# A four-layer conditioned transformer on eight cores: order of value tiles, negative rows and condition products

## The chip, the cores and the metric

The kernel runs on one Trainium2 chip, as one program on its 8 cores. Each core works alone: no core sends data to another. Each has TensorE (matrix products), VectorE, ScalarE and GpSimd, and SyncE (SP below), which only issues DMAs here. The metric is the device time of the slowest core in microseconds (us). A profile is of one execution, and the page and the answers are for core 1, its slowest, unless another core is named.

## The reference, cut to what matters

Two batches of 1024 tokens with 288 channels go through four layers, L0 to L3. All four have this form (L1 has affine norms, L1 and L2 another GELU, and L2 attends over heads within a token and not over tokens):

```
ada = silu(c) @ ada_w + ada_b                       # six rows of 288 a batch: the modulations
shift1, scale1, gate1, shift2, scale2, gate2 = split(ada, 6)
h = layernorm(x) * (1 + scale1) + shift1
q, k, v = h @ W_qkv + b                             # 16 heads of 18
x = x + gate1 * (softmax(q k^T / sqrt(18)) v @ W_proj + b)
h = layernorm(x) * (1 + scale2) + shift2
x = x + gate2 * (gelu(h @ W_fc1 + b) @ W_fc2 + b)   # hidden width 1152
```

Everything is float32.

## The kernel before, in words

**Tiling.** Four cores share a batch. Each computes all 1024 tokens (8 tiles of 128) in L0, L1 and L2, and only its own two tiles in the last layer, L3, where the keys and values still take all eight. The code numbers layers `l` from 0; `CROSS` is 2 and `LAST` is 3.

**Precision.** Float32 operands are split into a high part (rounded by ScalarE) and a low part (the rest, by VectorE), and a product is three or seven TensorE products over these parts. So behind each transpose stands a copy on ScalarE (`high_parts`) and a subtraction on VectorE (`low_parts`).

**Entry to attention (L0, L1, L3).** Query and key rows are computed in four chunks; their parts are stacked by SP's DMAs into `q_stack` and `k_stack` (in L3 `q_last`), 54 rows a head. Two more rows a head hold ones on the key side (loaded from `hT_x`) and, on the query side, the negative row maximum in two parts: so that the score product gives score minus maximum at once. The maxima come from units: a unit is two score products of 512 columns (`auxiliary`, line 1694), reduced by VectorE from PSUM (line 1297). The first pass needs 16 units in L0 and L1 and 8 in L3. Then comes the split: VectorE takes the negative maximum (line 1300), TensorE transposes it (line 1699), VectorE writes its two parts to `neg_parts` (lines 1307, 1309), and four small DMAs, on SP, put them into the query stack (line 678). Behind the split stand six spare units of the next pass (four in L3), and then the scores (line 1724), the exponential on ScalarE (line 1025) and the weighting of the values (line 1739), in 64 turns for L0 and L1 and 32 for L3. The list `first` in `aux_plan` holds the units and the split in order; `queries_and_keys` on TensorE weaves them with the chunks and the eight value tiles (`value_tile`, seven products of 288 columns, line 1453). ScalarE copies each value tile out of PSUM (line 991); a tile from the fifth on needs the bank of the fourth before it. GpSimd splits the weights of the hidden layer once the last value tile is computed, because they overwrite the weights it reads.

**SP's queue** is in order. At the entry of L0 and L1 it loads chunk 0, the ones rows, the negative rows of the first pass, then chunk 1. In L3 it loads chunk 0, the ones rows, chunks 2, 1 and 3, and then the negative rows.

**After attention.** The output is transposed and projected. VectorE adds the rows to x and normalises half of the tokens (`scales`, `apply_norm`, lines 1109 to 1150), TensorE transposes them (line 1439), and the hidden layer's first half begins, once all eight rows are added. Between the additions VectorE computes the low parts of the transposes, and then the norm of the second half, ahead of the hidden low parts in its queue (line 1362). The hidden products use two PSUM banks: the fifth needs the third's GELU, which needs the first low part (two buffers of `hid`).

**The condition** of the next layer (`condition(l + 1)`, 12 products in four column groups, line 1416, into bank 7) stands between the projections and these transposes, with six identity products (`keep_awake`, line 1426) behind it and six behind the transposes. ScalarE copies it out (`copy_mods`, line 905), SP sends it to memory and back to all partitions (lines 594, 596), and GpSimd finishes it (lines 740 to 748, four operations for L1, one for L2 and for L3). It is used a whole half hidden layer later.

## Time and profile before

| what | value |
|---|---|
| time, median of 2 runs | 994.13 us (994.11 to 994.15) |
| the profiled execution's own time | 996.21 us |
| its span, slowest core | 994.4 us, cores from 979.9 to 994.4 |
| granted TensorE clock, mean | 0.930 on core 1, 0.928 on core 0 |
| TensorE / VectorE / ScalarE / GpSimd busy | 88% / 67% / 50% / 21% |
| chain that ended last | TensorE 70%, VectorE 16%, DMA 5%, ScalarE 5% |

The chain is followed back from the last instruction, at each step to what released it, so its shares say where time would be saved first. A granted clock of 1 is TensorE at 2.4 GHz, 0.5 at 1.2 GHz. Timelines merge like instructions that follow each other; the last bracket of a row is the engine's idle time before it and what ended that.

### The profile page before, as it was taken

The page shows a single profiled execution, that of the slowest core. Times are in us where ns is not written, and L with a number is a line of the kernel's source. Part 1 is how long each engine was busy: PE and PEld are TensorE (multiplying, and loading weights), DVE is VectorE, ACT ScalarE, POOL GpSimd, SP SyncE. Part 2 cuts the span into 40 slices and gives each one's busy share as a digit, 9 for nine tenths or more (in the row PEclk, how much of TensorE's full clock was granted, in tenths as well). Part 3 has the DMA queues.
Part 4 walks back from the last instruction along what each step waited for, and adds up shares of the span by engine and source line. Part 5 has one row for each costly group of instructions (what it writes and reads, how often), then busy time and mean ns, then how long its engine had stood idle before and what let it go on. Part 6 is the DMA issues. An engine that isn't in the chain of part 4 may idle for free.

```text
span 994.4 us, 14554 instructions; the slowest of 8 cores (979.9 to 994.4 us)
## 1 busy us (share of the span) xinstructions
PE 871.4 (88%) x5760; PEld 546.3 (55%) x5760; DVE 664.7 (67%) x1088; ACT 499.1 (50%) x926; POOL 207.2 (21%) x210
## 2 busy tenths in 40 slices
PE   1778999999879988899999988999788999865967
PEld 1544333333568865433333356887677888752437
DVE  4786999993482888699999448374624746836822
ACT  1314778778442621477778855242044236221753
POOL 2125124000020020512500000003387000326500
PEclk9997999999989998599999999999589999985998
DMA  7223320000510011332000044103435100153000
GB/s 184 63 83 98 100 64 21 1 1 2 139 52 1 17 51 49 100 97 64 20 2 2 1 117 85 12 1 73 96 92 133 67 1 1 57 124 99 21 1 13
DMA packets 20323, 54.81 MB, mean 55 GB/s; under 512 B 4530, under 2 KB 8916, under 8 KB 20255
## 3 DMA queue, kind: packets, MB, share of 16 engines
q1 hardware_dynamic: 15103, 38.44, 15.1%
q0 software_dynamic: 5152, 15.44, 5.7%
q8 instruction: 46, 0.75, 0.3%
q14 instruction: 22, 0.18, 0.1%
HBM read 32.96 MB, written 0.34 MB: 33 GB/s over the span
## 4 chain that ended last, share of the span: by engine, by line
PE 70%; DVE 16%; DMA 5%; ACT 5%; SPq 2%; issue 1%; DVEq 0%; ACTq 0%
PE ps L1453 18%; PE ps L1739 13%; PE ps L1724 12%; PE ps L1694 8%; DVE maxima L1297 4%; ACT prob L1025 3%; PE ps L1826 3%; PE ps L1828 3%; PE ps L1827 3%; PE ps L1439 2%; PE ps L1613 2%; DVE H L1143 1%; DVE cross_neg L1188 1%; PE ps L1703 1%; DMA k_stack<-low 1%
## 5 line engine op out<-in xcount | busy, mean ns | idle before, releaser
L1297 DVE TENSOR_REDUCE maxima<-ps 128x2 f32<-128x1024 f32 x288 | 340.4, 1221 | 61.4 <-PE ps L1694 57.9
L1025 ACT ACTIVATE prob<-ps 128x512 f32<-128x512 f32 x576 | 301.3, 610 | 107.0 <-PE ps L1724 104.0
L1739 PE MATMUL ps<-prob,V 128*32 128x512 f32 (+1 forms) x1280 | 160.8, 575 | 3.9 <-ACT prob L1025 2.7
L1724 PE MATMUL ps<-q_stack,k_stack 56*128 56x512 f32 x512 | 149.1, 476 | 3.2 <-ACT prob L1025 3.2
L1724 PEld LDWEIGHTS ps<-q_stack,k_stack 56*128 56x128 f32 x512 | 69.1, 189 | 120.6 <-ACT prob L1025 102.2
L1694 PE MATMUL ps<-k_stack,q_stack 54*128 54x512 f32 x512 | 112.1, 475 | 14.1 <-DVE maxima L1297 10.5
L1694 PEld LDWEIGHTS ps<-k_stack,q_stack 54*128 54x128 f32 x512 | 50.4, 194 | 62.4 <-DVE maxima L1297 40.8
L1044 ACT ACTIVATE hid<-ps 128x512 f32<-128x512 f32 (+1 forms) x63 | 35.7, 567 | 89.3 <-PE ps L1453 77.8
L1826 PE MATMUL ps<-w_hi,hid_hi 128*128 128x288 f32 x234 | 71.3, 305 | 0.0
L1828 PE MATMUL ps<-w_lo,hid_hi 128*128 128x288 f32 x234 | 69.0, 295 | 0.0
L1827 PE MATMUL ps<-w_hi,hid_lo 128*128 128x288 f32 x234 | 69.0, 295 | 0.0
L1362 DVE TENSOR_TENSOR hid_lo<-hid,hid_hi 128x512 fp32r<-128x512 f32 (+1 forms) x63 | 40.8, 652 | 35.7 <-ACT hid_hi L1049 35.6
L1453 PE MATMUL ps<-hT_hi,w_hi 128*128 128x512 f32 (+1 forms) x126 | 50.5, 400 | 12.8 <-ACT hid L1044 7.5
L1439 PE MATMUL ps<-ident,H 128*128 128x128 f32 (+1 forms) x228 | 35.2, 316 | 27.0 <-DVE H L1150 27.0
L820 POOL TENSOR_TENSOR raw<-raw,mods 128x864 f32<-128x864 f32 (+3 forms) x24 | 37.2, 1551 | 89.4 <-DMA k_stack<-low 79.8
L1243 DVE TENSOR_TENSOR x<-x,ps 128x288 f32<-128x288 f32 x50 | 21.9, 452 | 49.0 <-PE ps L1829 41.5
L1739 PEld LDWEIGHTS ps<-prob,V 128*32 128x32 f32 x1280 | 25.5, 109 | 47.1 <-ACT prob L1025 31.1
L1453 PE MATMUL ps<-hT_lo,w_hi 128*128 128x512 f32 (+1 forms) x126 | 48.9, 388 | 0.0
L1453 PE MATMUL ps<-hT_hi,w_lo 128*128 128x512 f32 (+1 forms) x126 | 48.8, 387 | 0.0
L1315 DVE RECIPROCAL inv_den<-ps 128x16 f32<-128x16 f32 (+1 forms) x20 | 4.9, 247 | 65.4 <-PE ps L1703 65.3
L1439 PEld LDWEIGHTS ps<-ident,H 128*128 128x128 f32 (+1 forms) x228 | 31.0, 159 | 31.4 <-DVE H L1150 29.8
L718 POOL TENSOR_TENSOR w_lo<-raw,w_hi 128x768 fp32r<-128x768 f32 (+1 forms) x24 | 46.1, 1922 | 2.0
(188 smaller groups left out, 1453.4 us busy)
## 6 DMA issues: line engine op xcount, KB each, us to landing
ada_tile<-ada_w SPq DMA_DIRECT2D x3, 1944.0 KB
raw<-w_fc POOLq DMA_DIRECT2D x12, 432.0 KB, 4.0
raw<-w_fc POOLq DMA_DIRECT2D x12, 384.0 KB, 3.9
raw<-w_qkv SPq DMA_DIRECT2D x8, 432.0 KB, 11.4
q_stack<-high SPq DMA_DIRECT2D x24, 144.0 KB
k_stack<-high SPq DMA_DIRECT2D x24, 144.0 KB
mods<-mods_scratch SPq DMA_DIRECT2D x3, 864.0 KB, 4.4
raw<-w_fc_x POOLq DMA_DIRECT2D x8, 220.5 KB, 3.3
```

Of the source, the lines that this page charges most:

```text
L718: nc.gpsimd.tensor_tensor(lo, src, hi.bitcast(F32), ALU.subtract).then_inc(pool_chain, 1)
L1025: nc.scalar.activation(prob[:, turn % 2, k], ps[:, score_bank(l, u)], ACT.Exp, scale=ATTN_SCALE).then_inc(exp_done, 1)
L1297: nc.vector.reduce_max(dst, ps[:, bank:bank + 2], AX_X).then_inc(aux_free, 1)
L1362: nc.vector.tensor_tensor(hid_lo[:, i % FC, 0:width], hid[:, i % 2, 0:width], hid_hi[:, i % FC, 0:width].bitcast(F32), ALU.subtract).then_ ...
L1439: ins = nc.tensor.transpose(dst, src, ident[:])
L1453: ins = nc.tensor.matmul(dst, s, m, start=(n == 0), stop=(n == len(stationary) - 1))
L1694: ins = nc.tensor.matmul(ps[:, bank + h % 2], q_of(l, h, TERMS, slice(t * P, (t + 1) * P)), k_of(h, TERMS, slice(half * HALF, (half + 1) * ...
L1724: ins = nc.tensor.matmul(ps[:, score_bank(l, u), j * width:(j + 1) * width], k_of(head, SROWS, slice(kc * P, (kc + 1) * P)), q_of(l, head, ...
L1739: ins = nc.tensor.matmul(ps[TILE_HEADS * j:TILE_HEADS * (j + 1), 7, 0:width], V[:, kc, head * VW:head * VW + TILE_HEADS], prob[:, turn % 2 ...
L1826: nc.tensor.matmul(bank, hid_hi[:, c, cols], w2_hi[:, c], start=(c == 0), stop=False)
L1827: nc.tensor.matmul(bank, hid_lo[:, c, cols], w2_hi[:, c], start=False, stop=False)
L1828: nc.tensor.matmul(bank, hid_hi[:, c, cols], w2_lo[:, c], start=False, stop=False)
```

## The change

Four edits. In L0 and L1 value tiles 4 to 7 are woven behind the units ahead of the split, and behind each of the six spare units stand two identity products. Of the first pass's four negative rows, two (L0, L1) or all four (L3) are issued by ScalarE, just ahead of its first exponential. In L3 the ones rows are issued behind chunk 2 instead of chunk 0. And the condition products of the next layer go behind the transposes of the second norm's first half, its copy on ScalarE behind their high parts, without identity products; only the second hidden product waits for the copy.

```diff
+FIRST_ROWS = [2] * LAST + [4]
-    "neg": [NEG_LOADS * len(PASSES[l]) for l in range(L)],
+    "neg": [max(0, NEG_LOADS * len(PASSES[l]) - FIRST_ROWS[l]) for l in range(L)],
...
+        first_rows_loaded = sem("first_rows_loaded")
...
                 for e in FIRST_LOADS[l]:
                     load_chunk(e)
-                    if e == 0:
+                    if e == FIRST_LOADS[l][l == LAST]:
...
-                    for parity in range(2):
+                    for parity in range(2 - FIRST_ROWS[l] // 2 if p == 0 else 2):
...
+                    act.wait_ge(aux_free, before("aux", l) + AUX[l].index(("split", 0)) + 1)
+                    pairs = STAGE_HEADS[l] // 2
+                    m = pairs * TILES[l]
+                    for parity in range(2 - FIRST_ROWS[l] // 2, 2):
+                        for j in range(2):
+                            row = pair_stack(l, 0)[lane_rows(parity, 1, TERMS + j), 0:pairs, 0:TILES[l] * P]
+                            act.dma_start(row.bitcast(F32).rearrange("p h (a t) -> p (h a) t", t=P),
+                                          neg_parts[parity * m:(parity + 1) * m, 0, j].bitcast(F32)).then_inc(first_rows_loaded, 16)
...
+                mlp = 6 + 3 * HALVES[l] * (l != CROSS)
+                high_parts(l, mlp, 0, width)
                 if l + 1 < L:
                     copy_mods(l + 1)
-                mlp = 6 + 3 * HALVES[l] * (l != CROSS)
-                high_parts(l, mlp, 0, width)
...
                     for i, item in enumerate(first[8:]):
                         auxiliary(item)
-                        if i < 2:
+                        if i + 2 < TT:
                             value_tile(i + 2)
-                        elif 0 <= i + 8 - MAX_UNITS[l][0] < 4:
-                            value_tile(i + 12 - MAX_UNITS[l][0])
+                        elif i + 8 > MAX_UNITS[l][0]:
+                            if i + 9 - MAX_UNITS[l][0] == 2:
+                                pe.wait_ge(v_done, before("values", l + 1))
+                            keep_awake(2, 2)
...
-                            pe.wait_ge(neg_rows_loaded, 16 * (before("neg", l) + NEG_LOADS * (p + 1)))
+                            pe.wait_ge(neg_rows_loaded, 16 * (before("neg", l) + NEG_LOADS * (p + 1) - FIRST_ROWS[l]))
+                            pe.wait_ge(first_rows_loaded, 16 * sum(FIRST_ROWS[k] for k in range(l + 1) if k != CROSS))
...
-                if l + 1 < L:
-                    condition(l + 1)
-
-                    keep_awake(4, 6)
                 mlp = 6 + 3 * HALVES[l] * (l != CROSS)
                 h_mlp = 3 + HALVES[l] * (l != CROSS)
                 transpose_h(l, 0, tiles, h_mlp)
                 if l + 1 < L:
-                    pe.wait_ge(mods_copied, mod_count(l + 1, 0))
-                    keep_awake(7, 6)
+                    condition(l + 1)
...
+                        if i == 1 and l + 1 < L:
+                            pe.wait_ge(mods_copied, mod_count(l + 1, 0))
```

## Rows read from the trace of the kernel before

**Rows 1.** Timeline of VectorE, L0, entry: start us, length us, what.
```profile
66.99 6.88 DVE L1297 TENSOR_REDUCE maxima<-ps 128x2 f32<-128x1024 f32 x6 [0.33 <-PE ps L1694]
```
**Rows 2.** Timeline of TensorE, L0, entry: units, split, first scores.
```profile
64.89 0.50 PE L1694 MATMUL ps<-k_stack,q_stack 54*128 54x512 f32 x2
...
66.44 0.77 PE L1694 MATMUL ps<-k_stack,q_stack 54*128 54x512 f32 x4
...
74.24 0.37 PE L1699 MATMUL ps<-ident,neg_max 128*16 128x128 f32 x1 [1.78 <-DVE neg_max L1300]
...
85.01 0.39 PE L1724 MATMUL ps<-q_stack,k_stack 56*128 56x512 f32 x2
```
**Rows 3.** Timeline of TensorE, L1, split and first scores.
```profile
395.89 0.37 PE L1699 MATMUL ps<-ident,neg_max 128*16 128x128 f32 x1 [1.78 <-DVE neg_max L1300]
...
407.77 0.40 PE L1724 MATMUL ps<-q_stack,k_stack 56*128 56x512 f32 x2
```
**Rows 4.** Timeline of TensorE on core 0, L0, split and first scores.
```profile
74.66 0.37 PE L1699 MATMUL ps<-ident,neg_max 128*16 128x128 f32 x1 [1.78 <-DVE neg_max L1300]
...
84.13 0.39 PE L1724 MATMUL ps<-q_stack,k_stack 56*128 56x512 f32 x2
```
**Rows 5.** Chain that ended last, L3, entry: start us, us, what.
```profile
881.55 10.72 DMA k_stack<-low
...
901.22 8.97 DMA q_last<-neg_parts
```
**Rows 6.** Timeline of TensorE, L3, first scores.
```profile
910.33 0.79 PE L1724 MATMUL ps<-q_last,k_stack 56*128 56x256 f32 x4 [7.78 <-DMA q_last<-neg_parts]
```
**Rows 7.** Timeline of VectorE, L3, the spare units.
```profile
899.35 4.62 DVE L1297 TENSOR_REDUCE maxima<-ps 128x2 f32<-128x1024 f32 x4
```
**Rows 8.** The tile cross_neg in L2: its four small loads by SP.
```profile
DMA to landing us min/median/max: 2.1/2.2/2.2
```
**Rows 9.** Stretches: length, busy us and instructions by engine, PEclk, DMA share, GB/s.
```profile
885.00:910.00 25.00, 6.66 (x21) 2.51 (x19) 9.96 (x11) 1.89 (x3) 13.88 (x14) 0.60 0.61 145
...
291.00:296.00 5.00, 4.63 (x15) 3.88 (x16) 1.61 (x3) 3.26 (x7) 0.00 (x0) 0.51 0.01 3
```
**Rows 10.** Timeline of TensorE, L0, condition, transposes, first and fifth hidden product.
```profile
271.81 2.38 PE L1416 MATMUL ps<-ada_tile,c_wide 97*32 97x432 f32 x24
...
275.57 1.47 PE L1439 MATMUL ps<-ident,H 128*128 128x128 f32 x12
...
279.83 0.47 PE L1453 MATMUL ps<-hT_hi,w_hi 128*128 128x512 f32 x1 [1.44 <-DVE x L1243]
...
291.37 0.80 PE L1453 MATMUL ps<-hT_hi,w_hi 128*128 128x512 f32 x1 [4.86 <-ACT hid L1044]
```
**Rows 11.** Timeline of VectorE, L0: beginning and end of both norms.
```profile
269.36 0.38 DVE L1109 BATCH_NORM_AGGREGATE mv<-stats 128x2 f32<-128x6 f32 x4
...
274.61 0.29 DVE L1150 COPY H<-H 128x256 f32<-128x256 f32 x1
...
280.54 0.38 DVE L1109 BATCH_NORM_AGGREGATE mv<-stats 128x2 f32<-128x6 f32 x4
...
289.73 0.29 DVE L1150 COPY H<-H 128x256 f32<-128x256 f32 x1
```
**Rows 12.** Timeline of GpSimd, L0: first and last of four operations.
```profile
281.73 1.87 POOL L742 TENSOR_SCALAR mods<-mods 128x576 f32<-128x576 f32 x1 [119.38 <-DMA mods<-mods_scratch]
...
286.70 1.40 POOL L748 TENSOR_TENSOR mods<-mods,ln_row 128x576 f32<-128x576 f32 x1
```
**Rows 13.** Timeline of TensorE, L1, fifth hidden product.
```profile
613.18 0.50 PE L1453 MATMUL ps<-hT_hi,w_hi 128*128 128x512 f32 x1 [1.33 <-ACT hid L1044]
```
**Rows 14.** Timeline of SP's queue, L0: issue of the negative rows.
```profile
75.27 2.74 SPq L678 DMA_DIRECT2D q_stack<-neg_parts  x4
```
**Rows 15.** Waits of SP's queue, L3: us in total, times, longest.
```profile
SPq L659 <- ACT high L970: 1.2, 1, 1.2
```
**Rows 16.** Spans of the cores.
```profile
core 0: 993.0 us, clock 0.928
```

## The prediction

> **What bounds the kernel now.** I read the chain of waits first: seven tenths of it are TensorE, the rest mostly VectorE, with two DMA waits near the end. So a stall of TensorE that is removed is worth its length, as long as the next engine is not late. The waits of TensorE by cause and the timelines around the three places that the diff touches follow.
>
> *Entry to attention, layers 0 and 1.* After the fourth value tile TensorE has only row-maximum units left and VectorE's reduction paces it: six reductions in 6.88 us, 1.15 each [rows 1]. A unit with a value tile takes TensorE 1.55 us (64.89 to 66.44 [rows 2]). So TensorE idles before the split, and then has four value tiles in its way, in part at 1.2 GHz: split at 74.24, first scores at 85.01, 10.8 us [rows 2]; layer 1 11.9 us [rows 3]; core 0, the next slowest, 9.5 us in layer 0 [rows 4].
>
> *Entry to attention, last layer.* The chain holds two DMA waits: 10.72 us for key rows, and 8.97 us between the issue of the last negative row and its landing, for 2 KB pieces [rows 5]. TensorE stands 7.78 us for it before the scores [rows 6]. VectorE had its four spare units from 899.35 for 4.62 us, to 904.0 [rows 7]. Small rows on an idle queue land in 2.2 us [rows 8]; here they stand behind the third and fourth chunk in SP's queue, while DMA engines are 0.61 busy [rows 9].
>
> *After the projections.* In layer 0 TensorE computes the condition (271.81, 2.38 us) and identities, transposes at 275.57, starts the first hidden product at 279.83, and stands 4.86 us at the fifth, to 291.37 [rows 10]. The low parts of the hidden tiles wait behind VectorE's second norm. That norm takes 9.5 us (280.54 to 290.0), the first took 5.5 (269.36 to 274.9) [rows 11]. Beside the second stand four GpSimd operations on the modulations, 281.73 to 288.1 [rows 12], which began when the modulations of the next layer landed: the copy of the condition, two transfers. The two engines disturb each other. In layer 1, with one such operation, TensorE stands 1.33 us [rows 13].
>
> **The change, part by part.** Everything is worked out on core 1 of the profiled execution, 996.2 us (span 994.4); the median of the runs is 994.1, 2.1 lower, and the differences carry over.
>
> 1. *Value tiles ahead of the split, layers 0 and 1.* Tiles 4 to 7 go behind units 10 to 13, at 1.55 a pair: unit 13 starts at 64.89 + 4 x 1.55 = 71.1, tile 7 at 71.5, units 14 and 15 at VectorE's pace end about 75.5, the split comes at about 75.9, 1.6 later than 74.24. Behind it only six spare units are left: VectorE's copy and subtraction 1.0 (the rows' issue begins 75.27, 1.0 behind the split [rows 2, 14]), then five and a half reductions of 1.15: the scores start about 6.3 after the split, at 82.2. That is 2.8 earlier in layer 0. Layer 1 goes from 11.9 to 7.9: 3.9 with rounding, I take 3.8. On core 0 it is 9.5 - 7.9 = 1.5 in layer 0 and I take the same in layer 1, as its tiles ran mostly at 2.4 GHz. Twelve identity products (two behind each spare unit, about 0.25 us a pair) fit in VectorE's pace: a unit needs TensorE 0.43 of 1.15. Without that cover they cost 1.5 a layer. GpSimd waits for the last value tile before it splits the hidden weights, so its work starts 10 us sooner; VectorE then reduces from PSUM. Reductions at VectorE's pace read PSUM and not SBUF as the norm does, so I take nothing; the bounds are 0 and one GpSimd operation of 1.6 us on the small maximum behind the sixteenth unit [rows 12]. The first turns of scores may come at either clock, as now.
>
> 2. *Negative rows, layers 0 and 1: two of four by ScalarE's queue.* The four issues on SP take 2.74 us from 75.27 [rows 14]; two by two in two queues they take 1.4 from 76.9, and land near 80.5 with 2.2 [rows 8], before the scores at 82.2. Nothing waits behind ScalarE's new wait: its next instruction is the first exponential, which needs these rows anyway. On SP the load of chunk 1 comes at the same time within 0.3. Cost nothing; if GpSimd's weights, now earlier, hold the rows up, they have 1.7 us of cover.
>
> 3. *Last layer: all four by ScalarE's queue.* ScalarE is idle. Its four issues at SP's pace put the last at 901.22 [rows 5], plus 2.2 [rows 8] gives 903.4; VectorE's spare units end at 904.0 [rows 7]. Scores at 904.0 instead of 910.33: 6.3. Bounds: behind everything in flight, as now, 0; landing as on the idle queue, 6.3 (VectorE then decides). I take the idle queue's, since the 2 KB are a few small packets and stand behind no megabytes of their own queue. *The skill speaks against it:* the Trainium skill, DMA: Bandwidth & Descriptors, Issuing engines are not separate DMA queues, says that issuing from several engines only saves the sequencer's time, the same 16 engines doing the work. By that the sum would be 6.3 smaller; it is rival B. The ones rows go behind chunk 2. SP stands 1.2 us for ScalarE's cast of that chunk before it issues it [rows 15], with the ones rows already gone, so no issue time is gained; between 0 and 1.4 us (two issues, by rows 14) I take 0. They are needed only at the scores. Chunks 1 and 3 must land for turn 2, at about 904.0 + 5.4; they stand ahead of the rows that land at 910.2 now, so they may cost 0 to 0.8; I take 0.
>
> 4. *Transposes ahead of the condition, layers 0, 1, 2.* TensorE now idles until VectorE's norm ends (274.9, from about 271.8) and transposes at once: 0.67 sooner than 275.57. VectorE's own row additions allow 0.45 of it. The idle time may cost the clock: at 1.2 GHz the transposes take 2.9 instead of 1.5, the low parts then start 0.6 later than now, and condition and transposes reach about 282, later than 279.83 by 1.5 to 2.5. The condition ends about 278.8 at full clock instead of 274.2: the modulations land, and GpSimd starts, 4.6 later, at 286.3 (6 later at half clock). By then VectorE's second norm is done: 280.1 + 5.5 = 285.6 instead of 290.0. The fifth product starts 1.4 behind it, at 287.0: 4.4 sooner. The stall being short, TensorE also keeps 2.4 GHz: its clock is 0.51 from 291 to 296 with 4.63 of 5 us busy [rows 9], which costs about 2 us. Upper end 6.4, lower end (half clock in the transposes) 4.4; I take 5.4. Now late next: the hidden low parts beside the four GpSimd operations, at worst one per GpSimd operation, some 1.6 us, against 1.6 us of a hidden product: covered. In layers 1 and 2 only 1.33 us [rows 13] stands to be won; full clock gives +1.0, half clock -0.8 to -1.5; I take 0 for each. ScalarE copies the condition after the high parts, and the second product waits for it, which the first covers (1.6 against 0.5).
>
> *Sum.* Core 1: 2.8 + 3.8 + 6.3 + 5.4 = 18.3, span 976.1. Core 0: 1.5 + 1.5 + 6.3 + 5.4 = 14.7 from 993.0 [rows 16], span 978.3. Core 0 becomes the slowest: 994.4 - 978.3 = 16.1, so 994.1 - 16.1 = **978.0 us**.
>
> **Rivals.** A change of 2% (19.9 us) is about what I count as different from none.
>
> A, *everything holds and the clock too*: all cores gain like core 1 in part 1, layer 0 gives 6.4, layers 1 and 2 a microsecond each: 18.3 + 1.0 + 2.0 = 21.3, 972.8 us. For it: the identity products keep TensorE awake. Against: 3.3 us of idle in three places. Chance 0.25.
>
> B, *ScalarE's queue gains nothing*, the engines being the limit: 978.0 + 6.3 = 984.3. For it: GpSimd's weights land late in this stretch too, at 0.61 DMA share. Against: 2 KB took 8.97 us, which is a queue and no bandwidth. 0.15.
>
> C, *the norm is slow for another reason than GpSimd*, or the disturbance only moves onto the hidden low parts and the stall comes back there: layer 0 gives 0.5, 982.9 us. Against: the same operations are fast in the first norm. 0.12.
>
> D, *slower than before*: TensorE's clock. It idles in three norms unfilled; if it falls there and takes long to come back, and the scores' first turns run at 1.2 GHz in layers 0 and 1, TensorE-bound work costs half of the time at the low clock. To outweigh the 16.1 it must spend 32 us more at 1.2 GHz; with 40 us the time is 998. Against: after 291.37 the clock was back in about 5 us. 0.04. That the edits are reordered away cannot be, as the queues are written by hand.
>
> The forecast itself has 0.44. **Range** 968 to 987: below it holds A with some 5 us more (the first turns of scores all at 2.4 GHz, chunk 2 sooner by 1.4, the modest terms at their ends); above, B at 984.3 and C with 2 to 3 us of clock lost. Left out are D, and B together with C. By the same cases: faster by over 2% (under 974.2) 0.26, within 2% 0.71, slower 0.03.
>
> **What would show it.** Right: in layers 0 and 1, ScalarE's eight copies of value tiles end before the negative maxima are transposed, and split to scores is about 6.3 us; in the last layer TensorE's wait before the scores is under 1 us with the neg rows issued by ScalarE; the four GpSimd operations start after VectorE's second norm, which takes 5.5; the stall at the fifth hidden product is under 1.5. Wrong: rows still landing near 910; the norm still 9 us; a granted clock well below 0.93 on core 1; turn 2 of the last layer waiting for chunk 3; a first hidden product in layers 1 and 2 over 2 us later behind the projections than the 8.0 of rows 10.

## The result, and the profile after

The changed kernel takes 982.4 us (median of 11 runs, 980.1 to 987.9), against 994.1 before; the ratio is 0.989, interval 0.987 to 0.992. The forecast was 978.0. In the profiled execution (984.5 us) the slowest core is core 3, 982.7, and the median core ends at 976.8 instead of 986.6, 9.8 sooner. Some executions of every kernel have a pair of cores or more at a lower clock over the whole span and take longer for it, so the ratios leave the longest of them out, and of the table of experiments the last column of tiles_behind, pool_later and chunk3_mid, which were profiled in such an execution, is not to be compared. The timelines below are of core 1, as before the change; it went from 994.4 to 979.6. Line numbers have moved: 1694 is now 1708 (units), 1699 is 1713 (split), 1724 is 1739 (scores), 1426 is 1437 (identities), 1439 is 1450 (transposes), 1416 is 1427 (condition), 1453 is 1464, 1297 is 1308, 678 is 680; ScalarE's row DMAs are line 1024. In the kernels of the experiments they differ from these by a few lines.

To see where the time went I cut the span at instructions that both kernels have, and took for each stretch the median over the eight cores of one profiled execution (us; these are differences of first starts). The cores of one execution differ: by 5 to 7 us from the start to the first split (69.5 to 74.7 before, 70.4 to 77.0 after), by 3 from split to scores (9.5 to 12.8 before in layer 0), by about one behind the projections before. Differences of a microsecond or two in the entries mean little by themselves.

| stretch | before | after | moved | forecast, core 0 / core 1 |
|---|---|---|---|---|
| L0: start to split, split to scores | 73.3 + 10.7 | 74.9 + 11.5 | +2.4 | -1.5 / -2.8 |
| L0: the turns | 169.5 | 168.2 | -1.3 | (0) |
| L1: entry to split, split to scores | 44.7 + 10.1 | 44.8 + 10.3 | +0.3 | -1.5 / -3.8 |
| L1: the turns | 169.4 | 168.3 | -1.1 | (0) |
| L3: entry to split, split to scores, turns | 41.3 + 12.0 + 46.0 | 38.8 + 12.8 + 45.9 | -1.8 | -6.3 |
| L0: projections to second layer | 8.2 + 11.6 + 11.6 | 8.9 + 7.0 + 9.5 | -6.0 | -5.4 |
| L1: projections to fifth hidden product | 8.2 + 8.1 | 10.0 + 7.2 | +0.9 | 0 |
| L2: the same | 8.2 + 8.0 | 5.1 + 7.6 | -3.5 | 0 |

The eight rows sum to -10.1. So two thirds of the sum came, but not from where the forecast put most of it: the entries, with the turns behind them, gave 1.5 instead of 9.3 to 12.9, and layer 2, which was to give nothing, gave 3.5.

**Entry of layer 0, core 1.** TensorE's timeline, which answers to [rows 2]:

```profile
76.95 0.37 PE L1713 MATMUL ps<-ident,neg_max 128*16 128x128 f32 x1 [2.50 <-DVE neg_max L1311]
77.25 0.80 PE L1708 MATMUL ps<-k_stack,q_stack 54*128 54x512 f32 x2
77.98 1.22 PE L1437 MATMUL ps<-ident 128*128 128x128 f32 x4
79.13 0.79 PE L1708 MATMUL ps<-k_stack,q_stack 54*128 54x512 f32 x2
...
88.50 0.79 PE L1739 MATMUL ps<-q_stack,k_stack 56*128 56x512 f32 x2
```

VectorE's timeline, same stretch, answering to [rows 1]; and the stretches from the split on (length, then busy us and instructions of TensorE, its weight loads, VectorE, ScalarE, GpSimd, then granted clock, DMA share, GB/s):

```profile
79.97 1.23 DVE L1308 TENSOR_REDUCE maxima<-ps 128x2 f32<-128x1024 f32 x1 [0.65 <-PE ps L1708]
...
77.00:88.50 11.50, 11.50 (x38) 7.28 (x39) 7.73 (x8) 0.00 (x0) 9.91 (x11) 0.50 0.55 154
88.50:96.00 7.50, 7.50 (x29) 3.67 (x30) 4.90 (x5) 4.25 (x8) 4.17 (x5) 0.50 0.81 200
96.00:110.00 14.00, 13.95 (x87) 5.38 (x85) 12.95 (x14) 11.33 (x22) 0.00 (x0) 0.97 0.02 5
```

The pair of identity products behind each unit is four instructions and 1.15 us (77.98 to 79.13), and a unit takes 0.73 (77.25 to 77.98). VectorE's reduction takes 1.23 and then waits 0.65 for TensorE. So TensorE, not VectorE, paces the spare units: 6 x 1.88 = 11.3 us, where 6.3 was forecast for split to scores. And TensorE, busy in all 11.50 of 11.50 us, stays at half clock (0.50) until between 96 and 97. TensorE's wait for the negative maximum ahead of the split grew from 1.78 [rows 2] to 2.50 us, 0.7 of the 0 to 1.6 that the prediction allowed and took as 0.

**Entry of the last layer, core 1.** The chain of waits (start, length, what), then TensorE's timeline. They answer to [rows 5, 6]:

```profile
883.39 0.62 ACTq L1024
...
886.49 8.98 DMA q_last<-neg_parts
```

```profile
876.56 1.22 PE L1708 MATMUL ps<-k_stack,q_last 54*128 54x512 f32 x4 [3.64 <-DMA k_stack<-low]
...
882.36 0.37 PE L1713 MATMUL ps<-ident,neg_max 128*8 128x128 f32 x1 [1.76 <-DVE neg_max L1311]
...
895.60 0.80 PE L1739 MATMUL ps<-q_last,k_stack 56*128 56x256 f32 x4 [8.89 <-DMA q_last<-neg_parts]
```

The rows, now in ScalarE's queue, take 8.98 us from the last issue to landing, as long as in SP's (8.97). TensorE stands 8.89 us for them. What did move is the split: the wait for key rows is 3.64 us, where the list of waits of before has 7.0.

**Behind the projections of layer 0, core 1.** TensorE, VectorE and GpSimd, answering to [rows 10 to 12]:

```profile
277.19 2.47 PE L1450 MATMUL ps<-ident,H 128*128 128x128 f32 x12 [3.24 <-DVE H L1161]
279.59 3.07 PE L1427 MATMUL ps<-ada_tile,c_wide 97*32 97x432 f32 x24
...
289.59 0.50 PE L1464 MATMUL ps<-hT_hi,w_hi 128*128 128x512 f32 x1 [0.28 <-ACT hid L1055]
...
282.70 0.38 DVE L1120 BATCH_NORM_AGGREGATE mv<-stats 128x2 f32<-128x6 f32 x4
...
287.95 0.29 DVE L1161 COPY H<-H 128x256 f32<-128x256 f32 x1
...
290.64 1.79 POOL L744 TENSOR_SCALAR mods<-mods 128x576 f32<-128x576 f32 x1 [125.87 <-DMA mods<-mods_scratch]
```

This went as forecast: the second norm takes 5.5 us (282.70 to 288.24) and not 9.5, GpSimd's operations begin behind it, and the stall at the fifth hidden product is 0.28 us and not 4.86. Transposes and condition run partly at half clock (2.47 and 3.07 us instead of 1.47 and 2.38).

**Layers 1 and 2, core 1.** The same place, TensorE's timeline of the kernel before in layer 2, and under it VectorE's beginning and end of the norm:

```profile
782.02 2.38 PE L1416 MATMUL ps<-ada_tile,c_wide 97*32 97x432 f32 x24
784.33 1.61 PE L1426 MATMUL ps<-ident 128*128 128x128 f32 x12
785.77 1.47 PE L1439 MATMUL ps<-ident,H 128*128 128x128 f32 x12
...
777.01 0.38 DVE L1109 BATCH_NORM_AGGREGATE mv<-stats 128x2 f32<-128x6 f32 x4
782.26 0.29 DVE L1150 COPY H<-H 128x256 f32<-128x256 f32 x1
```

And of the changed kernel, layer 1 and then layer 2:

```profile
592.74 2.82 PE L1450 MATMUL ps<-ident,H 128*128 128x128 f32 x12 [3.21 <-DVE H L1161]
...
774.13 1.53 PE L1450 MATMUL ps<-ident,H 128*128 128x128 f32 x12 [0.53 <-DVE H L1161]
```

In layer 2 VectorE's norm was ready at 782.55, half a microsecond after the condition products had begun, and the transposes stood behind condition and identities until 785.77, 3.2 us. Now they wait 0.53 us. In layer 1 the wait is 3.21 us, and the clock falls in it: 2.82 us for transposes that took 1.47.

### The profile page after: what moved, and what is told of

It reads as the page before. It is cut to its first block, busy times and chain, and to the rows that moved or that the text cites. A ratio compares the mean times of both kernels' runs of the same rounds, so it can differ in the third digit from the quotient of the medians.

```text
span 982.7 us, 14510 instructions; the slowest of 8 cores (973.3 to 982.7 us)
## 1 busy us (share of the span) xinstructions
PE 878.0 (89%) x5736; PEld 547.9 (56%) x5736; DVE 661.8 (67%) x1088; ACT 499.6 (51%) x926; POOL 207.9 (21%) x210
## 4 chain that ended last, share of the span: by engine, by line
PE 72%; DVE 14%; DMA 5%; ACT 5%; SPq 2%; issue 2%; ACTq 0%; DVEq 0%
PE ps L1464 16%; PE ps L1754 14%; PE ps L1739 12%; PE ps L1708 9%; PE ps L1839 4%; ACT prob L1036 3%; PE ps L1841 3%; PE ps L1840 3%; DVE maxima L1308 3%; PE ps L1450 2%; PE ps L1627 2%; DVE H L1154 1%; PE ps L1437 1%; DVE H L1095 1%; DVE cross_neg L1199 1%
## 5 line engine op out<-in xcount | busy, mean ns | idle before, releaser
L1373 DVE TENSOR_TENSOR hid_lo<-hid,hid_hi 128x512 fp32r<-128x512 f32 (+1 forms) x63 | 43.0, 686 | 33.3 <-ACT hid_hi L1060 33.2
L920 ACT CAST hT_hi<-ps 128x512 fp32r<-128x512 f32 (+1 forms) x40 | 21.3, 568 | 78.2 <-PE ps L1450 78.1
L1450 PEld LDWEIGHTS ps<-ident,H 128*128 128x128 f32 (+1 forms) x228 | 30.8, 159 | 38.9 <-DVE H L1161 37.5
```

The lines of the kernel that those rows point to most:

```text
L1373: nc.vector.tensor_tensor(hid_lo[:, i % FC, 0:width], hid[:, i % 2, 0:width], hid_hi[:, i % FC, 0:width].bitcast(F32), ALU.subtract).then_ ...
L1450: ins = nc.tensor.transpose(dst, src, ident[:])
```

## The experiments

All of them in one table, stretches as above (medians over the cores of one profiled execution each, us). A ratio is to the kernel before, on the same chip. Identity pairs count in "split to scores" of layers 0 and 1.

| kernel | ratio, interval | L0 split to scores | L0 turns | L0 first to fifth hidden | L3 entry to split | L3 split to scores | L3 turns | median core |
|---|---|---|---|---|---|---|---|---|
| before | 1 | 10.7 | 169.5 | 11.6 | 41.3 | 12.0 | 46.0 | 986.6 |
| after | 0.989 (0.987 to 0.992) | 11.5 | 168.2 | 7.0 | 38.8 | 12.8 | 45.9 | 976.8 |
| cond_alone | 0.991 (0.987 to 0.996) | 10.9 | 169.4 | 7.6 | 41.1 | 12.7 | 44.9 | 979.9 |
| pool_late | 1.001 (0.996 to 1.005) | 9.7 | 169.3 | 11.8 | 41.3 | 12.9 | 44.9 | 985.1 |
| pool_later | 0.992 (0.983 to 1.002) | 9.8 | 169.4 | 7.6 | 41.3 | 12.0 | 44.9 | 987.2 |
| no_pairs | 0.981 (0.974 to 0.987) | 6.4 | 169.5 | 6.9 | 37.6 | 13.4 | 45.6 | 972.2 |
| dense | 0.984 (0.980 to 0.988) | 9.0 | 168.4 | 7.3 | 37.6 | 12.8 | 45.1 | 971.2 |
| tiles_behind | 0.988 (0.980 to 0.996) | 12.7 | 168.2 | 7.1 | 37.7 | 13.6 | 45.2 | 983.2 |
| ones_alone | 1.001 (0.997 to 1.006) | 11.2 | 169.4 | 11.7 | 37.6 | 19.6 | 45.0 | 990.6 |
| rows_by_sp | 0.997 (0.994 to 0.999) | 11.5 | 168.6 | 7.3 | 37.7 | 19.4 | 45.7 | 984.4 |
| chunk3_late | 0.994 (0.991 to 0.997) | 11.4 | 169.2 | 6.6 | 37.6 | 4.7 | 59.3 | 982.0 |
| chunk3_mid | 0.992 (0.986 to 0.997) | 11.5 | 168.4 | 6.9 | 38.9 | 10.5 | 48.2 | 985.3 |
| weights_late | 0.987 (0.982 to 0.992) | 10.9 | 168.3 | 7.4 | 38.8 | 11.7 | 45.8 | 976.5 |
| combo | 0.986 (0.981 to 0.990) | 6.4 | 169.6 | 6.8 | 37.5 | 10.4 | 47.4 | 971.5 |

### The condition behind the transposes

**cond_alone**: the kernel before with this edit alone.

```diff
+                mlp = 6 + 3 * HALVES[l] * (l != CROSS)
+                high_parts(l, mlp, 0, width)
                 if l + 1 < L:
                     copy_mods(l + 1)
-                mlp = 6 + 3 * HALVES[l] * (l != CROSS)
-                high_parts(l, mlp, 0, width)
...
-                if l + 1 < L:
-                    condition(l + 1)
-
-                    keep_awake(4, 6)
...
                 transpose_h(l, 0, tiles, h_mlp)
                 if l + 1 < L:
-                    pe.wait_ge(mods_copied, mod_count(l + 1, 0))
-                    keep_awake(7, 6)
+                    condition(l + 1)
...
+                        if i == 1 and l + 1 < L:
+                            pe.wait_ge(mods_copied, mod_count(l + 1, 0))
```

> The kernel before with the condition edit alone (part 4). Theory T1: the edit carries nearly the whole gain, by two things: in L0 the GpSimd operations start behind VectorE's second norm and the stall at the fifth hidden product goes (5 to 6 us), and in L2 the transposes no longer stand behind condition and identities, which held them 3.3 us after the norm was ready. 994 - 9 = 985 us, ratio 0.990. Rival R1, as the prediction had it: only L0 gains, 5.4, 988.7 us, ratio 0.9945, and L2's hidden layer starts no sooner behind its projections than before (8.0 us from the condition's old place).

Measured: ratio 0.991, first to fifth hidden product 7.6 us, and the median core 6.7 sooner. Most of what the changed kernel gained is this edit's. It holds layer 2's 3.1 us as well (8.2 to 5.1 from projections to first hidden product).

**pool_late**, **pool_later**: the kernel before, and GpSimd's four operations on layer 1's modulations wait for VectorE's norm, with TensorE's order untouched. This parts the order from the disturbance.

```diff
                 pool.wait_ge(mods_loaded, 16 * (l + 1))
+                if l == 1:
+                    pool.wait_ge(h_ready, 6)
```

> The kernel before, with one added wait: in layer 0 GpSimd begins its four operations on the next layer's modulations only once VectorE has finished the second half of the second norm. Nothing else moves, TensorE's order of condition and transposes included. T10 (the two engines disturb each other): VectorE's second norm takes 5.5 us instead of 9.5, the stall ahead of the fifth hidden product (4.86) goes below 1.5 us, and the first to fifth hidden product takes about 7.2 us instead of 11.6; the end of the median core comes 4 to 6 us sooner. R10 (the norm is slow for another reason, or the disturbance moves onto the hidden low parts): the norm stays over 8 us, or the stall comes back within the next hidden products, and the end moves by less than 1 us.

In pool_late the wait was for a count of 4, which is reached at the transposes of the attention output, before GpSimd comes to it. So the run tells nothing on the two theories, and stands as a repeat of the kernel before: ratio 1.001, the stall 4.74 us. With the count of 6, which is the second norm's end:

> The kernel before, with the wait that pool_late meant to add and placed one stage too early (there it was met before GpSimd came to it, so that run changed nothing). Here GpSimd begins its four operations on the next layer's modulations in layer 0 only when VectorE has finished the second norm's second half; TensorE's order is the kernel before's. T10 (the two engines disturb each other): GpSimd's first operation moves from 281.7 to about 285.6, the second norm takes 5.5 us instead of 9.5, the stall ahead of the fifth hidden product goes from 4.86 to under 1.5, first to fifth product about 7.2 us instead of 11.6; a ratio of 0.994 to 0.996. R10 (another reason, or the disturbance only moves onto the hidden low parts): the norm stays over 8 us, or the fifth to the last product of that half takes longer by what the stall gave; a ratio of 0.999 to 1.001.

Timelines of GpSimd, VectorE and TensorE in pool_later, core 1:

```profile
284.66 1.91 POOL L744 TENSOR_SCALAR mods<-mods 128x576 f32<-128x576 f32 x1 [124.30 <-DVE H L1152]
...
278.92 0.38 DVE L1111 BATCH_NORM_AGGREGATE mv<-stats 128x2 f32<-128x6 f32 x4
...
284.16 0.29 DVE L1152 COPY H<-H 128x256 f32<-128x256 f32 x1
...
285.80 0.50 PE L1455 MATMUL ps<-hT_hi,w_hi 128*128 128x512 f32 x1 [0.92 <-ACT hid L1046]
```

Nothing but GpSimd's start moved, and the norm takes 5.5 us (278.92 to 284.45), the stall is 0.92. That the two engines disturb each other in this norm is shown. How is seen in the kernel before, between [rows 11] and [rows 12]: VectorE's timeline, in the first norm and then in the second, and GpSimd's, core 1:

```profile
272.18 0.16 DVE L1127 TENSOR_TENSOR newton<-newton,rstd 128x4 f32<-128x4 f32 x1
...
283.86 1.28 DVE L1127 TENSOR_TENSOR newton<-newton,rstd 128x4 f32<-128x4 f32 x1
285.18 0.16 DVE L1129 SCALAR_TENSOR_TENSOR newton<-newton 128x4 f32<-128x4 f32 x1
...
283.69 1.43 POOL L744 TENSOR_TENSOR ln_row<-mods,ln_row 128x576 f32<-128x576 f32 x1
```

A VectorE operation on four elements a partition with two tensors to read, 0.16 us in the first norm, takes 1.28 us in the second, and ends (285.14) when GpSimd's operation ends (285.12); its neighbour that reads one tensor takes 0.16. The Trainium skill, SBUF — State Buffer, SBUF: two separate sides, says that the two engines share one pair of ports, which an instruction of either holds to its end, and names VectorE operations with two inputs from SBUF among those that must wait. The trace agrees.

The rest of that half layer is not slower for it (10.2 us from the fifth product on, against 11.6), so the disturbance did not only move. The ratio, 0.992 with an interval to 1.002, bears the 0.995 that was expected and is too wide to say more.

### The value tiles and the identity pairs

**no_pairs**: the changed kernel without the identity products in layers 0 and 1. **dense**: in place of each pair one product of 512 columns in fp32r, of the kind of the value tiles'.

```diff
-                            if i + 9 - MAX_UNITS[l][0] == 2:
-                                pe.wait_ge(v_done, before("values", l + 1))
-                            keep_awake(2, 2)
+                            pass                                  # no_pairs
```

```diff
-                            keep_awake(2, 2)
+                            nc.tensor.matmul(ps[:, 2], hT_hi[:, 0, 0:P], hT_hi[:, 0, 0:HALF], start=True, stop=True)
```

> The changed kernel without the twelve pairs of identity products of L0 and L1. Theory T3: the pairs (four TensorE instructions each, 1.2 us at 1.2 GHz) pace the spare units at 1.87 us instead of VectorE's 1.15 while the clock stays low, so without them split to first scores falls from 11.5 to about 7 us in both layers and the time by 6 to 8: 975 us, ratio 0.981. Rival R4: the first turns then run at 1.2 GHz for longer, and what the stretch gains is lost in them: 981 to 983 us, ratio 0.988, with the last scores of L0 and L1 where they are.

> The changed kernel with one product of 128 x 128 by 128 x 512 float32r elements behind each of the six spare units instead of two identity products, and without their wait for the value copies' order (the wait itself stays); its result is not used. Theory T7: what lets the clock fall is that the identity products keep TensorE busy but hardly active; a dense product of 0.21 us (0.43 at 1.2 GHz) fits in VectorE's pace at either clock (0.72 + 0.43 = 1.15), so split to scores is about 6.3 us, and the granted clock in the stretch is above that of the changed kernel's 0.50 (core 1, first 11.5 us behind the split); time 973 to 976, ratio 0.980. Rival R9: the clock stays at 1.2 GHz all the same, and the time is that of the kernel without pairs, within 1 us. Rival R10: the clock is unmoved and the products slow the pace, split to scores over 8 us.

TensorE's timeline in no_pairs, core 1, layer 0, and its stretches:

```profile
75.52 0.37 PE L1711 MATMUL ps<-ident,neg_max 128*16 128x128 f32 x1 [2.50 <-DVE neg_max L1311]
...
81.33 0.79 PE L1706 MATMUL ps<-k_stack,q_stack 54*128 54x512 f32 x2 [0.34 <-DVE maxima L1308]
81.92 0.63 PE L1737 MATMUL ps<-q_stack,k_stack 56*128 56x512 f32 x2
...
76.00:84.00 8.00, 5.38 (x16) 2.17 (x18) 7.36 (x8) 1.08 (x2) 6.90 (x8) 0.50 0.54 153
84.00:96.00 12.00, 11.74 (x58) 4.78 (x56) 9.30 (x8) 7.40 (x14) 6.75 (x8) 0.67 0.65 173
```

VectorE paces the units again, and split to scores is 6.4 us (81.92 - 75.52): the number of the forecast, whose other term, the split 1.6 us later, is there too. The kernel comes out faster than the changed one, 0.981 against 0.989, though the intervals just touch. The pairs cost 5.1 us in layer 0 and 4.2 in layer 1 (6.1 against 10.3) at the entry while the turns are 1.3 and 1.2 shorter with them (169.5 to 168.2, 169.5 to 168.3): 6.8 in all, of which the end of the median core shows 4.6. The rows fit this for the turns: without pairs the clock is 0.67 in the 12 us from 84, so 7.9 of them are at half clock, until about 92, 10 us of scores; with them it returns about 97, 8 us behind the first score. So the scores' slow stretch is 2 us shorter with the pairs, worth one, at a price of 5. That the pairs as such shorten the turns is not shown: tiles_behind, below, has none and its turns take 168.2 too. dense sits between: 9.0 at the entry, 168.4 in the turns, and the same total as no_pairs (0.984, intervals overlapping). Its stretches on core 1:

```profile
77.00:86.00 9.00, 9.00 (x21) 3.72 (x20) 7.59 (x8) 0.00 (x0) 7.74 (x9) 0.50 0.54 150
86.00:96.00 10.00, 9.76 (x46) 3.97 (x45) 7.40 (x7) 6.53 (x13) 6.14 (x7) 0.67 0.74 193
```

All of its 9.00 us from the split on (76.7) are busy at a clock of 0.50, and of the ten after them 6.6 are slow, until about 92.6. Counted from the split the clock is back after 16 us in dense and in no_pairs, and after 20 with the pairs. So the dense products bring it back no sooner than nothing does, and the pairs 4 us later. The theory written down ahead of dense fell: both rivals came, the clock that stays low and the slower pace. What does bring the clock back here is not settled.

**tiles_behind**: the changed kernel with value tiles 4 to 7 behind the split again, and no pairs.

```diff
-                        if i + 2 < TT:
+                        if i < 2:
                             value_tile(i + 2)
-                        elif i + 8 > MAX_UNITS[l][0]:
-
-                            if i + 9 - MAX_UNITS[l][0] == 2:
-                                pe.wait_ge(v_done, before("values", l + 1))
-                            keep_awake(2, 2)
+                        elif 0 <= i + 8 - MAX_UNITS[l][0] < 4:
+                            value_tile(i + 12 - MAX_UNITS[l][0])
```

> The changed kernel with value tiles 4 to 7 behind the split again and no identity pairs in L0 and L1 (part 1 undone). Theory T4: part 1 as built is worth nothing or costs a little, because the low clock and the pairs take what the order gives: 981 to 983 us, ratio 0.988 to 0.990. Rival R5, as the prediction had it: part 1 gives 3 to 6.6 us, so this kernel comes out at 985 to 989 us, ratio 0.991 to 0.995.

Measured: start to split 73.5, split to scores 12.7, turns 168.2, a sum of 254.4 against 254.6 in the changed kernel and 250.8 in no_pairs. That is 3.6 us for the tiles, but this kernel is not part 1 undone and nothing else, as two of its negative rows are still on ScalarE's queue. TensorE and ScalarE's queue in it, core 1:

```profile
87.06 0.79 PE L1736 MATMUL ps<-q_stack,k_stack 56*128 56x512 f32 x2 [2.83 <-DMA q_stack<-neg_parts]
...
82.01 1.13 ACTq L1024 DMA_DIRECT2D q_stack<-neg_parts  x1
```

ScalarE issues its two rows only behind its copy of the last value tile, 7.6 us behind the split (74.44), and TensorE stands 2.83 us for them; split to scores is 12.7 where the kernel before has 10.7. Against the kernel before (73.3 + 10.7 + 169.5 = 253.5) the tiles are worth 2.7 us in layer 0, which is core 1's forecast of 2.8, and with the pairs the layer is 1.1 slower than before. And two rows on ScalarE's queue cost nothing only as long as the tiles stand ahead of the split.

### The rows of the last layer

**ones_alone**: the kernel before with the ones rows behind chunk 2. **rows_by_sp**: the changed kernel with all negative rows on SP, in every layer.

```diff
-                    if e == 0:
+                    if e == FIRST_LOADS[l][l == LAST]:      # ones_alone, on the kernel before
```

```diff
-FIRST_ROWS = [2] * LAST + [4]
+FIRST_ROWS = [0] * L                                       # rows_by_sp, on the kernel after
```

> The kernel before with the ones rows of L3 behind chunk 2 alone. Theory T2: the ones rows held chunk 2 up on the DMA engines; TensorE's wait for k_stack in L3 falls from 7.0 to about 3.6 us and the split comes 3 us sooner, but the negative rows, last in SP's queue, land when they did, so that the first scores and the time stay: 994 us, ratio 1.000, with the wait for negative rows 3 us longer (10 to 11). Rival R2: the rows' landing moves with the split, 991 us, ratio 0.997. Rival R3, as the prediction had it: no wait changes at all.

> The changed kernel with all negative rows issued by SP again (L0, L1, L3); value tiles, ones rows and condition as changed. Theory T5: the own queue does matter in L3: rows at the end of SP's queue land 6 to 7 us later, as they did with the ones rows moved alone (19.6 us from split to scores on the median core against 12.8 in the changed kernel), so the time is 988 to 989 us, ratio 0.995; L0 and L1 keep 11.5 us. Rival R6, by the rule that a second issuing engine only saves the sequencer's time: L3 stays at 13 to 14 us from split to scores and the time at 982 to 983, ratio 0.989.

TensorE's timeline in ones_alone, core 1:

```profile
886.16 0.73 PE L1694 MATMUL ps<-k_stack,q_last 54*128 54x512 f32 x4 [2.48 <-DMA k_stack<-low]
891.67 0.37 PE L1699 MATMUL ps<-ident,neg_max 128*8 128x128 f32 x1 [1.76 <-DVE neg_max L1300]
911.00 0.80 PE L1724 MATMUL ps<-q_last,k_stack 56*128 56x256 f32 x4 [14.98 <-DMA q_last<-neg_parts]
```

The wait for key rows falls from 7.0 to 2.5 us, and the split comes 3.7 sooner (41.3 to 37.6). But the rows land no sooner: the scores start at 911.00, where they started at 910.33 [rows 6]. The gain turns into a longer wait for the negative rows, and into more than that: split to scores grows by 7.6 us where the split gained 3.7, the three stretches of the last layer together are 2.9 longer (102.2 against 99.3), and the ratio, 1.001, is too coarse for this. SP is still issuing chunk 3 when the split comes, so that it issues the rows about 3.3 us behind it on the median core and not 1.0. rows_by_sp says the same from the other side: 19.4 us from split to scores against 12.8 with ScalarE's queue. So ScalarE's queue is worth 6.6 us once the ones rows have moved. The ones rows alone give nothing or cost, both edits together 1.8 us of the stretch. ScalarE's queue with the ones rows in their old place was not run. In layers 0 and 1 rows_by_sp shows no difference (11.5 and 10.4, against 11.5 and 10.3), as was forecast.

**chunk3_late**, **chunk3_mid**: what the rows stand behind. Chunk 3 is issued behind the split; in chunk3_late only once the rows have landed.

```diff
-FIRST_LOADS = [[0]] * LAST + [[0, 2, 1, 3]]
-LATER_LOADS = [[[1], [2], [3]]] * LAST + [[]]
+FIRST_LOADS = [[0]] * LAST + [[0, 2, 1]]
+LATER_LOADS = [[[1], [2], [3]]] * LAST + [[[3]]]
...
+                    if l == LAST and p == 0:              # chunk3_late alone
+                        sp.wait_ge(first_rows_loaded, 16 * sum(FIRST_ROWS[k] for k in range(l + 1) if k != CROSS))
```

> The changed kernel, in L3 chunk 3 (1.5 MB, the last on SP's queue) issued only when the first negative rows have landed. Theory T6: ScalarE's small rows stand behind chunk 3's packets on the shared engines; without them they land about 3 us behind their issue, split to scores falls from 12.8 to about 6 us, and a new wait for chunk 3 comes in turn 2, 5 to 12 us; time between 977 and 986. Rival R7: the rows wait for something else (chunk 1, the ones rows or GpSimd's weights), and split to scores stays above 10 us.

> The changed kernel, but the fourth chunk of the last layer is issued by SP behind its wait for the split, at the same moment as ScalarE issues the negative rows, and not behind the landing of these rows. T11 (the rows' packets stand behind those of chunks issued before them, and packets issued beside them only share): split to first scores 5 to 8 us instead of 12.8, and turn 2's wait for the fourth chunk under 8 us instead of the 12.75 measured with the chunk behind the rows' landing; the stretch split to last scores about 56 to 59 us against 58.7 in the changed kernel. R11 (whatever is in flight holds the rows up, in order or not): split to scores over 10 us, and nothing won.

TensorE in chunk3_late, and the packets of the three DMA queues in 882 to 887 us there (queue, packets, MB, share of the 16 engines; q1 is SP's, q0 GpSimd's, q10 ScalarE's):

```profile
881.23 0.37 PE L1715 MATMUL ps<-ident,neg_max 128*8 128x128 f32 x1 [1.77 <-DVE neg_max L1313]
...
885.87 0.80 PE L1741 MATMUL ps<-q_last,k_stack 56*128 56x256 f32 x4 [0.30 <-DMA q_last<-neg_parts]
...
905.12 0.79 PE L1710 MATMUL ps<-k_stack,q_last 54*128 54x512 f32 x2 [12.30 <-DMA k_stack<-low]
...
q0 software_dynamic: 68, 0.16, 9.1%
q10 hardware_dynamic: 32, 0.01, 0.7%
q1 hardware_dynamic: 9, 0.01, 0.5%
```

The same five microseconds of the changed kernel, in which its rows are issued too (883.39 to 887.06), and, behind the dots, 880 to 897:

```profile
q1 hardware_dynamic: 177, 0.57, 46.5%
q0 software_dynamic: 59, 0.18, 13.7%
...
q1 hardware_dynamic: 521, 1.61, 42.1%
q0 software_dynamic: 258, 0.88, 20.2%
q10 hardware_dynamic: 32, 0.01, 0.5%
```

With chunk 3 out of the way all 32 packets of the rows run at once, and split to scores is 4.7 us, VectorE's units alone. In the changed kernel none of the rows' packets has run by 887, while chunk 3's run; all 32 of them run between 889 and 895. They hold 0.5% of the engines' time, so it is no bandwidth of theirs that is lacking; small transfers of one queue are held up by what another queue has in flight. Taken to its end the cure is worse: turn 2 then stands 12.3 us for chunk 3. In chunk3_mid, both issued at once, the rows come at 10.5 and the turns take 48.2: 58.7 together, as in the changed kernel (12.8 + 45.9). The time is moved and not saved. The theory that only what was issued before the rows delays them forecast 5 to 8 us here; 10.5 is the outcome of its rival, by which whatever is in flight does, in order or not. The order is worth 2.3 us of the wait.

rows_by_sp shows what the issue alone is worth. TensorE's split, and SP's queue, core 1:

```profile
882.84 0.37 PE L1713 MATMUL ps<-ident,neg_max 128*8 128x128 f32 x1 [1.76 <-DVE neg_max L1311]
...
887.49 3.33 SPq L680 DMA_DIRECT2D q_last<-neg_parts  x4
```

On core 1 SP begins to issue the rows 4.65 us behind the split, as it is still issuing chunk 3, and ScalarE 1.03 (883.39 - 882.36). That is 3.6 us, and split to scores differs there by as much (16.8 against 13.2). The cores are not alike in this: on the median core SP begins 3.6 us behind the split, so that the issue explains 2.6 of the 6.6 us. The Trainium skill, DMA: Bandwidth & Descriptors, Issuing engines are not separate DMA queues, says that only the sequencer's time is saved. The trace agrees on core 1 and not on the median core, where 4 us are left, and there the measurement decides. The Trainium skill, DMA: Bandwidth & Descriptors, Queues, rings and completion order, says that the write which signals a DMA's end lands only after every earlier write of that DMA engine, whatever the queue. The late landing behind another queue's chunk fits this, but it is not the main thing here: the rows' own packets run late, the first of them behind 889, and the landing at 895.47 (886.49 + 8.98) comes within a microsecond of the last. Why they run late is not shown.

**weights_late**: GpSimd's hidden weights in the last layer wait for the rows.

```diff
                             pool.wait_ge(v_ready, before("values", l + 1))
+                            if l == LAST:
+                                pool.wait_ge(first_rows_loaded, 16 * sum(FIRST_ROWS[k] for k in range(l + 1) if k != CROSS))
```

> The changed kernel, in L3 GpSimd starts on the hidden weights, and so issues its next loads, only when the first negative rows have landed. Theory T6 (the rows stand behind chunk 3): split to scores falls by 2 us at most, since GpSimd's packets are under a third of those in flight. Rival R8: GpSimd's loads are what holds the rows: split to scores falls to about 6 us. Its cost, the weights 12 us later, has cover until the hidden layer in both; time 976 to 983.

Split to scores 11.7 instead of 12.8, the ratio 0.987 against 0.989: GpSimd's weights (0.88 MB in that stretch) hold the rows up by about a microsecond. The rest is SP's chunk, as chunk3_late shows.

### Both findings together

**combo**: no_pairs with chunk3_mid's edit.

> The changed kernel without the identity products between the spare units (layers 0 and 1), and with the fourth chunk of the last layer issued behind the wait for the split. If both gains stand by themselves: 978.2 us (without the pairs alone) less what the chunk's place gives, 0 to 3 us, so 975 to 978.5, a ratio to the kernel before of 0.978 to 0.981. If the chunk is then missed in turn 2: 980 us or more.

Measured: 0.986 (0.981 to 0.990), no better than no_pairs alone; the median core ends at 971.5 against 972.2. From the entry of the last layer to its last scores it takes 95.3 us against 96.6, a gain inside what cores differ by. no_pairs keeps the lowest ratio: one edit taken out of the change, and about 0.8% below it, by intervals that just touch. The chunk's place adds nothing that can be measured.

## Why the prediction was right or wrong

The range held the time and 978.0 was 4.4 us too low. That it came so near is in part luck: the total hides misses on both sides, 9.3 to 12.9 us forecast at the entries, which lost 0.9, against 5.9 that the turns and layer 2 gave without a forecast.

- **Part 1, the tiles: the order was right, the cover was not.** The failed step is the cover: "Twelve identity products (two behind each spare unit, about 0.25 us a pair) fit in VectorE's pace". A pair is four instructions at half clock, 1.15 us. With a unit's 0.73 it is 1.88 against VectorE's 1.23. The trace of before had the price in view: the row at 784.33 above is 12 instructions for 6 identity products, 1.61 us at full clock, so 0.54 a pair, and 1.07 at 1.2 GHz. I had priced a pair as one product, and at 2.4 GHz in a stretch of which I said myself that it runs in part at 1.2. The text even gave the cost without the cover as 1.5 a layer; it was 5.1 and 4.2. The split came 1.6 (core median) to 2.7 us (core 1) later, as forecast or a little more; split to scores was 6.4 where the pairs were absent, so the tiles' order was worth its 2.7.
- **The turns** were left open "at either clock". They gave 1.3 and 1.1. Pairs are not needed for that (tiles_behind), and what sets it is open.
- **Part 2, rows of layers 0 and 1 at nothing**: held (11.5 with and without), but only beside part 1, by tiles_behind.
- **Part 3, the rows of the last layer: the failed step is "landing as on the idle queue", 2.2 us.** It was 8.98 again. I took the upper bound by arguing that the rows stand behind no megabytes of their own queue; what counts is what the others have in flight. The bound "behind everything in flight, 0" was the nearer one, and the row of 8.97 us behind chunk 3 the nearer row.
- **The ones rows at 0 (bounds 0 to 1.4)**: too small. They gave 3.7 us to the split in ones_alone, 2.5 in the changed kernel, at first sight a gift; but by themselves they lengthened split to scores by 7.6. Two terms that I summed as independent have one landing between them.
- **Part 4, layer 0**: mechanism and size held (5.4 forecast, 6.0 measured; stall 0.28, norm 5.5), and pool_later shows the cause. **Layer 1** at 0: it lost 0.9, inside the "-0.8 to -1.5" of half clock that I gave. **Layer 2** at 0 is the third failed step: I transferred layer 1's picture, in which only the short stall can be won. In layer 2 the norm was ready while the condition products ran, so the reorder gives TensorE 3.1 us at once. Two rows of the trace, the norm's end and the transposes' start, would have said so.
- **The rivals.** B's time (984.3) lies nearer than mine, and its outcome came, the rows no sooner behind the split; but not by its mechanism, since the queue did matter by 6.6 us. C fell with pool_later. A and D did not come: the clock stayed low in the spare units and returned in the first turns, and the mean is about what it was.

## What to carry to other kernels

Price filler work at the clock of the place where it stands and by the instructions that it becomes, and compare the sum with the pace of the engine it is to hide behind: "fits in the gap" is a subtraction, 1.23 - 0.73 = 0.50 us here against 1.15. A transfer of a few small packets can be as late beside another queue's megabytes as behind its own (8.98 and 8.97 us here), so the bound to take is the loaded row's and not the idle one's; two edits that end in the same landing are not to be added. And an edit that is repeated in several layers wants its two rows (when the input is ready, when the consumer starts) in each of them.

## What the runs showed of the hardware

- TensorE at half clock can be busy all the time and stay there: 19 us at 100% busy from 77 to 96 (clock 0.50 in both stretches), at first with identity pairs between the units; 9 us with dense products between them.
- Thirty-two packets, 0.5% of the DMA engines' time, landed 9 us behind the start of their last issue beside 1.6 MB of another queue. When that queue was quiet (chunk3_late) the four issues took from 882.26 to 884.72, and the scores that need the rows started at 885.87.
- An operation of VectorE on 128x4 elements with two inputs, 0.16 us by itself (272.18, first norm), took 1.28 beside one of GpSimd, until that had ended.
